# A long-convolution kernel on eight cores: the generated filter's head batches and their tables all on VectorE, with tables laid out head by head

## The edit

All 16 batches, in natural head order, and all tables are VectorE's. GpSimd keeps the weights of step 1, and then runs the rotation tables of the tower without a batch between them. In the far and the near tables the head is now the outer dimension, and a head's 16 or 8 entries lie side by side; the products that build them run over runs of 1 to 4 entries per head, and the seeds are written with a stride. The statistics of blocks 0 to 2 are taken together, and only block 3's squares are folded by VectorE.

```diff
-STATISTICS = (slice(0, 2), slice(2, 3), slice(3, 4))
-FOLDED = 2
+STATISTICS = (slice(0, 3), slice(3, 4))
+FOLDED = 3
...
-        tab_d = held(front, "tab_d", [P, 2, 8, 2, DV])
-        tab_p = held(front, "tab_p", [P, 2, 8, 2, PL])
-        far_d = held(front, "far_d", [P, 2, COARSE, DV])
-        far_p = held(front, "far_p", [P, 2, COARSE, PL])
+        tab_d = held(front, "tab_d", [P, 2, 2, H, 8])
+        far_d = held(front, "far_d", [P, 2, H, COARSE])
...
-                product([P, n, n_heads], [x[:, n:2 * n] for x in first], [x[:, 0:n] for x in first],
-                        [z[:, i, j:j + 1] for i in range(2)])
+                product([P, n_heads, n], [x[:, :, n:2 * n] for x in first], [x[:, :, 0:n] for x in first],
+                        [z[:, i, j].unsqueeze(2) for i in range(2)])
...
-                         far[:, part, :, t].rearrange("p a h -> p h a").unsqueeze(3).broadcast_to(wide_a), ALU.mult)
+                         far[:, part, t].unsqueeze(3).broadcast_to(wide_a), ALU.mult)
...
-                         near[:, part, :, 0, t].rearrange("p a h -> p h a").unsqueeze(2).broadcast_to(wide_p),
-                         near[:, 1 - part, :, 1, t].rearrange("p b h -> p h b").unsqueeze(3).broadcast_to(wide_p),
+                         near[:, part, 0, t].unsqueeze(2).broadcast_to(wide_p),
+                         near[:, 1 - part, 1, t].unsqueeze(3).broadcast_to(wide_p),
...
-            batch(0)
-            for k in range(EARLY, NPOW - 2):
-                rotation(k)
-            batch(1)
-            batch(2)
-            batch(3)
-            rotation(NPOW - 2)
+            for k in range(EARLY, NPOW):
+                rotation(k)
...
-            for i in range(3 * NB):
+            for i in range(BATCHES):
                 batch(i)
             dve.wait_ge(s_bin, 16)
             block_variances(0)
-            fold_squares(2)
+            fold_squares(3)
             dve.wait_ge(s_krs, 1)
             block_residual(0, range(C))
             block_residual(1, range(C))
-            fold_squares(3)
+            block_residual(2, range(2))
             block_variances(1)
```

More of the change, by code:

```diff
@@ L60 @@
 HIDDEN = (4, 5)
-STATISTICS = (slice(0, 2), slice(2, 3), slice(3, 4))
-FOLDED = 2
-DV = 3 * NB * GH
-PL = H - DV
+STATISTICS = (slice(0, 3), slice(3, 4))
+FOLDED = 3
+BATCHES = H // GH
+PER_BLOCK = BLOCK // GH
 DB = 3
@@ L179, in build_program @@
         x2s = held(front, "x2s", [P, H, C])
-        tab_d = held(front, "tab_d", [P, 2, 8, 2, DV])
-        tab_p = held(front, "tab_p", [P, 2, 8, 2, PL])
-        far_d = held(front, "far_d", [P, 2, COARSE, DV])
-        far_p = held(front, "far_p", [P, 2, COARSE, PL])
-        z_p = held(front, "z_p", [P, 2, 3, PL])
-        tmp_p = held(front, "tmp_p", [P, 2, 9 * PL])
+        tab_d = held(front, "tab_d", [P, 2, 2, H, 8])
+        far_d = held(front, "far_d", [P, 2, H, COARSE])
         tmp_s = held(front, "tmp_s", [P, 4, NL, H // 2])
         seeds = ExitStack()
-        z_d = held(seeds, "z_d", [P, 2, 3, DV])
-        tmp_d = held(seeds, "tmp_d", [P, 2, 9 * DV])
+        z_d = held(seeds, "z_d", [P, 2, 3, H])
+        tmp_d = held(seeds, "tmp_d", [P, 2, 9 * H])
         col = held(seeds, "col", [P, 11, H])
@@ L195, in build_program @@
         decay = held(seeds, "decay", [P, POWERS, H])
-        dpow_p = held(seeds, "dpow_p", [P, POWERS, PL])
         wcol = held(seeds, "wcol", [P, 9, H])
@@ L202, in build_program @@
         much_d = held(front, "much_d", [P, 2, DB, GH, COARSE * C])
-        fine_p = held(front, "fine_p", [P, 2, 2, GH, FINE])
-        much_p = held(front, "much_p", [P, 4, GH, COARSE * C])
         kblk = held(front, "kblk", [P, 2, A, C * BLOCK])
@@ L254, in build_program @@
         s_const, s_ident, s_dve, s_pool = (sem("s_" + n) for n in ("const", "ident", "dve", "pool"))
-        (s_turns, s_half, s_turn, s_frac, s_abs, s_trig, s_dpow, s_seed, s_lin, s_pseed, s_poles, s_mod, s_inv,
+        (s_turns, s_half, s_turn, s_frac, s_abs, s_trig, s_seed, s_lin, s_poles, s_mod, s_inv,
          s_weight) = (
-            sem("k_" + n) for n in ("turns", "half", "turn", "frac", "abs", "trig", "dpow", "seed", "lin", "pseed",
+            sem("k_" + n) for n in ("turns", "half", "turn", "frac", "abs", "trig", "seed", "lin",
                                     "poles", "mod", "inv", "weight"))
-        s_dq, s_dvm, s_pq, s_pvm, s_kp, s_ev = (sem("g_" + n) for n in ("dq", "dvm", "pq", "pvm", "kp", "ev"))
+        s_dq, s_dvm, s_kp, s_ev = (sem("g_" + n) for n in ("dq", "dvm", "kp", "ev"))
         s_wmean, s_wneg, s_wcen, s_winc, s_kb, s_sq, s_proj, s_fold, s_stat, s_cm, s_m2, s_kve, s_krs, s_res = (
@@ L293, in vec, with product @@
             return vecs[:, i:i + 1]
[L295 to L304, removed]
         def tables(eng, step, near, far, z, tmp, n_heads):
             tt = eng.tensor_tensor
-            def product(shape, dst, old, re_im, done=None):
+            def product(shape, dst, old, re_im):
                 n = 1
@@ L318, in product @@
                 x0, x1_ = (x.broadcast_to(shape) for x in old)
-                q = [tmp[:, i, 0:n].rearrange("p (k h) -> p k h", h=n_heads) for i in range(2)]
+                q = [tmp[:, i, 0:n].rearrange("p (h k) -> p h k", h=n_heads) for i in range(2)]
                 if len(shape) == 4:
-                    q = [x.rearrange("p (j k) h -> p j k h", k=shape[2]) for x in q]
+                    q = [x.rearrange("p h (j k) -> p h j k", k=shape[3]) for x in q]
                 tt(dst[0], x0, re, ALU.mult)
@@ L327, in product @@
                 step(tt(dst[1], dst[1], q[1], ALU.add))
[L329 to L335, removed]
+            by4 = [far[:, i, :, 4:COARSE].rearrange("p h (j k) -> p h j k", k=4) for i in range(2)]
+            product([P, n_heads, 3, 3], [x[:, :, :, 1:4] for x in by4],
+                    [far[:, i, :, 1:4].unsqueeze(2) for i in range(2)], [x[:, :, :, 0:1] for x in by4])
+            second = [near[:, i, 1] for i in range(2)]
+            product([P, n_heads, 3], [x[:, :, 5:8] for x in second], [x[:, :, 1:4] for x in second],
+                    [x[:, :, 4:5] for x in second])
+            first = [near[:, i, 0] for i in range(2)]
             def doubled(j):
                 n = 1 << j
-                product([P, n, n_heads], [x[:, n:2 * n] for x in first], [x[:, 0:n] for x in first],
-                        [z[:, i, j:j + 1] for i in range(2)])
+                product([P, n_heads, n], [x[:, :, n:2 * n] for x in first], [x[:, :, 0:n] for x in first],
+                        [z[:, i, j].unsqueeze(2) for i in range(2)])
             return doubled
@@ L345, in places @@
             if group == 0:
-                return ((far[:, part, 1:4], slice(7, 10)), (far[:, part, 4:13:4], slice(10, 13)))
-            return ((near[:, part, 1:4, 1], slice(4, 7)), (near[:, part, 4:5, 1], slice(3, 4)), (z[:, part], slice(0, 3)))
+                coarse = far[:, part].rearrange("p h a -> p a h")
+                return ((coarse[:, 1:4], slice(7, 10)), (coarse[:, 4:13:4], slice(10, 13)))
+            second = near[:, part, 1].rearrange("p h a -> p a h")
+            return ((second[:, 1:4], slice(4, 7)), (second[:, 4:5], slice(3, 4)), (z[:, part], slice(0, 3)))
         def sides(eng, much, rest, fine1, fine2, x, t, near, far):
@@ L401, in _ @@
                             pattern=[[-1, P]], channel_multiplier=1).then_inc(s_ident, 1)
[L403 to L408, removed]
+            g.memset(tab_d[:, 0, 1, :, 0], 1.0)
+            g.memset(tab_d[:, 1, 1, :, 0], 0.0)
+            g.memset(far_d[:, 0, :, 0], 1.0)
+            g.memset(far_d[:, 1, :, 0], 0.0).then_inc(s_const, 1)
             done = [0]
@@ L505, in _ @@
             tt(w_im, w_im, inv2, ALU.mult).then_inc(s_weight, 1)
[L508 to L538, removed]
+            for k in range(EARLY, NPOW):
+                rotation(k)
+            scale = vecs[:, SCL:SCL + NL].unsqueeze(2).broadcast_to([P, NL, H])
+            tt(cos_s[:], cos_t[:], scale, ALU.mult).then_inc(s_tab, 1)
             def kernel_rstd(i):
@@ L543, in kernel_rstd @@
                 tt(rsk[:, 3, b], rsk[:, 2, b], powers[:, 0, b], ALU.pow).then_inc(s_krs, 1)
-            batch(0)
-            for k in range(EARLY, NPOW - 2):
-                rotation(k)
-            batch(1)
-            batch(2)
-            batch(3)
-            rotation(NPOW - 2)
             kernel_rstd(0)
-            rotation(NPOW - 1)
-            scale = vecs[:, SCL:SCL + NL].unsqueeze(2).broadcast_to([P, NL, H])
-            tt(cos_s[:], cos_t[:], scale, ALU.mult).then_inc(s_tab, 1)
             kernel_rstd(1)
-            kernel_rstd(2)
             pool.wait_ge(s_tower, 48)
@@ L656, in projected @@
             def projected(s):
-                b, j = batch_at(s)
+                b, j = divmod(s, PER_BLOCK)
                 act.wait_ge(s_ev, s + 1)
@@ L662, in projected @@
                     wait(act, s_stat, b - 1)
-                h0 = heads_of(s)
+                h0 = s * GH
```

(49 more changed lines are left out.)

## What the kernel has to compute

```python
# 1. a diagonal state-space kernel: 128 heads, 64 states, 1024 positions, 32 "sequences"
dtA = A * dt[:, None]                              # (head, state), complex
Cc = Bc[None] * Cc * (exp(dtA) - 1.0) / A
V = exp(dtA[:, :, None] * arange(1024))            # (head, state, position)
h = 2.0 * einsum('chn,hnl->chl', Cc, V).real       # (32, 128, 1024)
# 2. four layers of (layernorm, silu, long convolution, residual, layernorm, MLP), 1024 -> 128 -> 1024
h = h + tower(layernorm(h))
# 3. a base matmul with gated LoRA experts, 1024 -> 1024
h = h + experts(layernorm(h))
```

## Baseline

| | |
|---|---|
| time, median of 3 | 282.64 us (282.17 to 284.0) |
| the profiled execution: its time, its span | 282.59 us, 280.7 us |
| busy, share of the span | DVE 86%, PE 72%, POOL 70%, PEld 63%, ACT 36% |
| the chain that ended last, by engine | PE 42%, POOL 33%, DVE 12%, ACT 5% |
| "fine" product of 512 elements, mean | DVE 1460 ns (24), POOL 1961 ns |
| PE matmul L1253 of VectorE's batches | idle before it 36.5 us, released by DVE much_d L923 |

### One profiled run, no edit

The page is one execution under the profiler, slowest core; times in us unless marked ns, Lnnn a source line. Parts: engine busy times, 40 slices in busy tenths (PEclk is TensorE's granted clock), DMA queues, the critical chain, the costliest instruction groups (busy, mean ns, idle before and its releaser), DMA issues.

```text
span 280.7 us, 4267 instructions; the slowest of 8 cores (276.7 to 280.7 us)
## 1 busy us (share of the span) xinstructions
PE 202.2 (72%) x1448; PEld 176.8 (63%) x1448; DVE 240.2 (86%) x543; ACT 101.7 (36%) x231; POOL 196.5 (70%) x275
## 2 busy tenths in 40 slices
PE   0589910053697079369249999999889999999992
PEld 0444610052597079369138888788678898989892
DVE  5899999999999989998896888888839797676662
ACT  2173110012434034809134677777542521020100
POOL 7899999999999999999666788888750404040300
PEclk9999975559759669859855999999999999999997
DMA  4999900000000000000000000000000012020202
GB/s 109 306 326 301 341 32 0 0 0 0 1 2 0 1 2 2 0 1 2 0 0 0 2 1 0 4 0 4 0 0 2 0 43 35 0 75 2 75 0 75
DMA packets 5718, 12.25 MB, mean 44 GB/s; under 512 B 577, under 2 KB 3521, under 8 KB 5186
## 3 DMA queue, kind: packets, MB, share of 16 engines
q1 hardware_dynamic: 5698, 12.00, 14.0%
HBM read 9.90 MB, written 2.10 MB: 43 GB/s over the span
## 4 chain that ended last, share of the span: by engine, by line
PE 42%; POOL 33%; DVE 12%; ACT 5%; issue 4%; DMA 1%; SPq 0%; POOLq 0%; DVEq 0%
PE psum L1308 6%; PE psum L1300 6%; PE psum L1370 6%; PE psum L1372 6%; PE psum L1371 5%; DVE fine_d L359 3%; POOL fine_p L359 3%; PE psum L1305 2%; DVE much_d L356 2%; POOL much_p L356 2%; ACT zb L714 2%; PE psum L1330 1%; POOL tmp_p L325 1%; POOL tmp_p L324 1%; PE psum L1401 1%
## 5 line engine op out<-in xcount | busy, mean ns | idle before, releaser
L1253 PE MATMUL psum<-much_d,fine_d 128*64 128x64 f32 x192 | 31.0, 264 | 36.5 <-DVE much_d L923 36.5
L1253 PEld LDWEIGHTS psum<-much_d,fine_d 128*64 128x64 f32 x192 | 24.5, 176 | 37.7 <-DVE much_d L923 37.5
L672 ACT ACTIVATE kt<-psum 64x256 f32<-64x256 f32 x32 | 19.4, 607 | 64.0 <-PE psum L1254 53.2
L359 DVE TENSOR_TENSOR fine_d<-tab_d 128x512 f32<-128x512 f32 x24 | 34.1, 1460 | 0.0
L1370 PE MATMUL psum<-wbh,xh 128*128 128x324 f32 (+1 forms) x96 | 33.4, 348 | 0.0
L1372 PE MATMUL psum<-wbh,xl 128*128 128x324 f32 (+1 forms) x96 | 32.5, 339 | 0.0
L1371 PE MATMUL psum<-wbl,xh 128*128 128x324 f32 (+1 forms) x96 | 32.5, 338 | 0.0
L616 POOL TENSOR_TENSOR rso<-rso,powers 128x1 f32<-128x1 f32 x4 | 2.6, 648 | 39.5 <-DVE rso L1138 39.5
L1254 PE MATMUL psum<-much_d,fine_d 128*64 128x64 f32 x192 | 30.2, 260 | 0.0
L580 POOL TENSOR_TENSOR wbl<-wraw,wbh 128x580 fp32r<-128x580 f32 x16 | 24.8, 1551 | 0.0
L1254 PEld LDWEIGHTS psum<-much_d,fine_d 128*64 128x64 f32 x192 | 24.5, 176 | 0.0
(11 more groups left out here) (289 smaller groups left out, 621.2 us busy)
## 6 DMA issues: line engine op xcount, KB each, us to landing
wraw<-wcat_t SPq DMA_DIRECT2D x4, 1160.0 KB, 16.0
w<-w_t SPq DMA_DIRECT2D x2, 1024.0 KB
out<-h SPq DMA_DIRECT2D x8, 162.0 KB, 4.5
out<-h SPq DMA_DIRECT2D x4, 188.0 KB, 2.7
winm<-win_t SPq DMA_DIRECT2D x1, 512.0 KB, 6.6
woraw<-wout_t SPq DMA_DIRECT2D x1, 512.0 KB, 13.6
lbraw<-lora_b SPq DMA_DIRECT2D x1, 512.0 KB, 13.8
bbase<-bbase_in SPq DMA_DIRECT2D x1, 512.0 KB, 14.5
```

Of the source, the lines that this page charges most:

```text
L359: yield tt(dst.rearrange("p h (b a) -> p h b a", a=8), near[:, part, :, 0, t].rearrange("p a h -> p h a").unsqueeze(2).broadcast_to(wide_p ...
L672: ins = a(kt[half * FINE:(half + 1) * FINE, :, :, h0:h0 + GH].rearrange("p a c h -> p h a c"), psum[0:FINE, ROTATED[s % 4], :].rearrange(" ...
L1253: mm(o, fine[:, 0, h], much, start=True, stop=False)
```

## A guess before measuring

VectorE and GpSimd together were taken to bound the kernel until the tower. Batches at 53 us instead of 72, with tables ending at 54.5, bring the last sum 19 us earlier: 282.6 - 19 = 264 us, range 257 to 273.

## Timing with the edit

The kernel now needs 5.4% less time.

| | before | after |
|---|---|---|
| median | 283.03 us (4 runs, 282.17 to 284.0) | 267.82 us (4 runs, 267.03 to 268.68) |
| ratio of the two | | 0.9462, 95% interval 0.9416 to 0.9509 |
| span of the profiled execution, slowest core | 280.7 us | 265.2 us |
| busy DVE, POOL | 240.2 us, 196.5 us | 221.5 us, 127.7 us |

Three executions that are not in the medians and ratios of this document, of 293.9 to 305.0 us, were slow because the cores of one die showed a lower granted clock.

The account below looks back on a forecast made before the run.

Parts of the forecast that it names:

- the two causes: Batches before the tower: VectorE and GpSimd slow each other down, and fine products read a near entry 768 bytes further per element.
- the batch's new price: VectorE's batches: with near entries contiguous, a fine product takes about 0.65 us, so 3.2 us a batch.
- the contention: Batches shared by both engines: one that leaves GpSimd costs VectorE about as much as it gives back to its neighbours.
- The step that VectorE is never idle up to the last sum: Before the tower: VectorE never idle from the first table product at 31.5 us to the last sum at 126.4; TensorE waits.
- The layout term: Fine products in VectorE's batches: contiguous near entries bring each from about 1.0 to about 0.65 us, 3.2 us a batch.
- The end of the tables: Table building for 128 heads instead of 96: about the same 22.6 us, at most 5 more, ending at 54.5.
- The batches: Sixteen batches on VectorE: 51 us, plus 2 for the rotations beside them, 53 us instead of 72.
- The way from the last sum to the tower: Last sum to first normalisation: stays at 12 us, perhaps a microsecond shorter, as VectorE folds one block less.

## Looking back

### Why the prediction was right, and where it missed

The forecast was 264 us, from a gain of 19; the kernel took 267.8 us, a gain of 15.2. The direction, the two causes and the batch's new price were right; three smaller terms were not, nor the size that it gave to the contention.

**The main cause.** Before, VectorE and GpSimd shared the making of 16 batches and took turns at reading SBUF, and half of VectorE's undisturbed time per batch (1.95 to 1.98 of 3.80 us) went into products with scattered reads. Both were taken away. The batches went from 72.3 to 53.7 us. With the new layout alone the kernel took 275.05 us; with all batches on VectorE alone, 278.56; with both, 267.8. That is 8.0 and 4.5 us apart from 283.0, and 15.2 together, 2.7 us more than the sum. The profiled executions show the excess in the batches (8.3 and 6.2 us shorter apart, 18.6 together, 4.1 more). Two things add to it: the layout pays on sixteen batches in place of twelve, four more at 0.76 us each, and with the layout alone the faster VectorE stood 3.46 us waiting, through TensorE, for a batch of GpSimd's. How the 4.1 us divide between them was not tried.

The step that VectorE is never idle up to the last sum was not quite so: before, it waited 0.80 us once, at 103.8 us, for TensorE. That changes nothing in the account.

**The layout term was right.** The step was: a fine product costs 1.0 us for a much product's 0.68 only since it reads an entry 768 bytes further at every element, and contiguous entries make it 0.65, so that a batch costs 3.2 us. Measured: 1.29 us for a pair, and a pitch of 3.14 us. With the old layout put back, and nothing else, the pair took 2.05 to 2.09 us, the pitch was 3.9 and the kernel 278.56 us. The much product, which reads a new far entry at every fourth element, took 0.68 to 0.69 us with either layout. Which of the two near operands of a fine product sets its time was not tried apart.

The Trainium skill, "SBUF — State Buffer", section "Door 1: The DMA port swizzle", says that consecutive accesses within a 16-byte line run at full bandwidth and each access that crosses to another line pays. This case agrees in direction: the pair of fine products and the step to the next operation took 2.01 us when the near entries were 768 bytes apart and 1.33 us when eight of them lay side by side, so 0.34 us less for each product of 512 elements.

**The contention was seen, and its size was misread.** The step was: a batch that leaves GpSimd costs VectorE about as much as it gives back. It gives back more. 24 products added on GpSimd, as many operations as its four batches had, and with nobody waiting for them, put 25.1 us on VectorE's batches and 25.3 us on the kernel: 1.04 us each, so 6.3 us for a batch of six, where VectorE makes a batch itself in 3.8 us with the old layout and 3.14 with the new one. An operation of VectorE beside one of GpSimd took 1.63 to 1.75 us, the sum of both alone (0.6 and 1.04). 48 fills on GpSimd, which read nothing, put nothing on it (267.2 us). The rows of the kernel before had it too: twelve batches at 3.8 us are 45.6 of the 72.3 us, and the other 26.7 us are 6.7 for each batch of GpSimd's, its rotations included. And with all batches on VectorE and the old layout, 3.7 of the batches' 66.1 us are above sixteen at 3.9: some 23 us of contention were gone, for some 17 us of work that VectorE took over. This misreading did not enter the sum, which took the pitch of undisturbed batches for all sixteen.

The Trainium skill, "SBUF — State Buffer", section "Who interferes with whom", says that a VectorE instruction with two SBUF inputs contends with a GpSimd instruction that reads SBUF, not with one that only writes it, and that the loser waits for the whole instruction. The runs with the added products and with the fills agree with all of it: 1.04 us per reading operation, none per writing one.

**The end of the tables** was put at 54.5 us and came at 56.0, and the step that failed is not the building. That was to take about the 22.6 us of before, and took 22.8: a far product of a third more elements took 1.60 us for 1.30, but a product of the first doubling of the near table took 0.36 to 0.51 us for 128 heads where most had taken 0.73 to 0.84 for 96. With the old layout and all tables on VectorE these took 0.28 to 0.38, so the shorter times go with what GpSimd did beside them, rotations in place of its own table products, and not with the layout. What was left out are the seeds that are written ahead of the first table product: 7.7 us for 5.7. A third more heads make 1.1 us of that (6.8 us with the old layout), and the strided writes of the new layout 0.9.

**The batches** were put at 53 us and took 53.7: fourteen at 3.14 us, and the first two, beside GpSimd's last rotation and the product behind it, at 4.7 and 5.0.

**The way from the last sum to the tower** was to stay at 12 us or lose one, as VectorE folds one block's squares less. It grew to 14.3. The fold that was saved had lain in a wait anyway; VectorE now stands idle for 5.54 us until the last squares are there, and does the ten residual operations, 3.61 us, only after folding them. With the residuals put ahead of the fold, that way took 11.4 to 12.9 us on the eight cores and the kernel 266.1 us. In the two kernels with the old split it was 12.0 and 12.1 us on the slowest core. With all batches on VectorE it was 14.3 us on every core with the new layout, and with the old one 14.3 to 14.5 on four cores and 12.9 on the other four. The difference between those is TensorE: it had contracted the last batch 3.5 us after VectorE's last sum where the way was 14.3, and 2.1 us after it where it was 12.9. In the changed kernel the projection and the statistics of a block (2.05 and 1.95 us) still stood ahead of the last two batches when VectorE, with a batch every 3.14 us, was at its last sum; on the four cores with the old layout where the way was 14.3 or more, that projection took 2.27 to 3.25 us. So some 1.4 of the 2.3 us go with TensorE being behind, and the rest with VectorE's new order of work; that order can hide both, as the run with the residuals first shows.

These terms (1.5, 0.7 and 2.3 us, the last against "stays") make up the 4.5 us that the first normalisation was short of the 19 forecast; the rest of the kernel gave 1 us back in the profiled runs (141.2 us for 142.2), which is within the spread of the cores.

### What to carry to other kernels

Before two engines split elementwise work, measure each one's operation alone and side by side: when both ran products with two operands in SBUF, VectorE paid the other's whole duration (1.04 us for each), so GpSimd's share is only worth having if it costs VectorE less than doing it, or if it falls into VectorE's idle time. Lay tables out in the order in which they are read by the operation that runs most often; it cost about 1 us here, in the strided writes of the seeds, and gave back 12 in the batches. When a stage gets shorter, look again at what fills the wait behind it: work that used to lie in it may now stand after it.

### What was not expected of the hardware

VectorE and GpSimd took turns, one operation each, though neither had anything else to wait for: 24 products of GpSimd (mean 1594 ns) lay beside 25 of VectorE (means of 1633 to 1751 ns). And the slower engine is not spared: with both engines' tables laid out head by head, a GpSimd product took 1.04 us while VectorE stood still, and its operations up to 1.7 us beside it.

An earlier start was not kept whole. With the residuals ahead of the fold the first normalisation came 2.0 us earlier on the average of the eight cores of the profiled executions, and the end 0.4 us earlier. The first 20 us after the first normalisation on core 0, first of the changed kernel and then of the one with the residuals first, and the same on the slowest core of the changed kernel (the table of windows: busy us of PE, PEld, DVE, ACT and POOL, then the granted clock, the DMA share and GB/s):

```profile
123.54:143.54 20.00, 14.63 (x82) 12.12 (x83) 18.31 (x59) 10.17 (x26) 15.16 (x19) 0.71 0.00 1
```
```profile
120.66:140.66 20.00, 15.06 (x68) 12.60 (x68) 16.32 (x51) 8.57 (x20) 13.69 (x16) 0.57 0.00 1
```
```profile
123.98:143.98 20.00, 15.06 (x67) 12.76 (x68) 16.31 (x50) 8.41 (x19) 13.69 (x16) 0.56 0.00 1
```

On core 0, TensorE had more of this stretch at 1.2 GHz and less at 2.4 GHz with the residuals first, and got 68 matmuls done where it got 82. The 2.9 us by which this core's first normalisation was earlier had shrunk to 0.6 us near the end of the tower (188.68 for 189.31, where VectorE makes the first `zl`). But the slowest core of the changed kernel shows 0.56 and 67 matmuls without the earlier start, and that of the kernel before 0.59 and 69. So the cores of one kernel differ in this stretch as much as the two kernels do, and whether the order of the work has a part in it is not shown.
